# Causal zeros in an attention stage: mask matmuls on the transposed scores, or GpSimd's affine select on the probabilities

## The edit

The mask matmul is dropped. After the exponentials of a head, GpSimd writes zeros into the two diagonal blocks of the probabilities in place (128 partitions x 256 float32) where the key's index is above the query's. The weighted sums wait for these selects instead of the exponentials. GpSimd's order becomes: selects of the first three heads of a group, the split of the maxima of the group three ahead, the select of the fourth head. The last key tile (64 keys, `last_scores`) keeps its mask matmul.

```diff
+        s_keep = sem("s_causal")
...
-                nc.tensor.matmul(o[:, LATER:512], kk[:, g, 0:P], q[:, head, :], start=False, stop=False, skip_group_check=True)
-
-                own = o[:, 0:2 * LATER].rearrange("p (t c) -> p t c", t=2)[:, :, 0:P]
-                nc.tensor.matmul(own, identb[:, :], spread(hideT, 1, 2), start=False, stop=True, skip_group_check=True).then_inc(s_kk, 1)
+                nc.tensor.matmul(o[:, LATER:512], kk[:, g, 0:P], q[:, head, :], start=False, stop=True, skip_group_check=True).then_inc(s_kk, 1)
...
-                pe.wait_ge(s_exp, place[("head", GQ * g + GQ - 1)] + 1)
+                pe.wait_ge(s_keep, GQ * g + GQ)
...
         def _(pool):
-
-            for g in range(KV):
+            select = nc.gpsimd.affine_select
+
+            def max_parts(g):
...
+            def causal(head):
+                pool.wait_ge(s_exp, place[("head", head)] + 1)
+                own = prob[:, (head // (2 * GQ)) % 2, head % (2 * GQ), 0:2 * LATER].rearrange("p (t c) -> p t c", t=2)[:, :, 0:P]
+                select(own, own, [[0, 2], [1, P]], ALU.is_ge, 0.0, base=0, channel_multiplier=-1).then_inc(s_keep, 1)
+
+            for g in range(-AHEAD, KV):
+                if g >= 0:
+                    for h in range(GQ - 1):
+                        causal(GQ * g + h)
+                if g + AHEAD < KV:
+                    max_parts(g + AHEAD)
+                if g >= 0:
+                    causal(GQ * g + GQ - 1)
```

## The computation

```python
qg = q.reshape(B, HKV, G, S, dk)                       # S = 320, G = 4
scores = jnp.einsum('bhgqd,bhkd->bhgqk', qg, k) / jnp.sqrt(jnp.float32(dk))
mask = jnp.triu(jnp.full((S, S), jnp.finfo(jnp.float32).min), 1)
attn = jax.nn.softmax(scores + mask, axis=-1)
out = jnp.einsum('bhgqk,bhkd->bhgqd', attn, v)
```

## Where the time went without the edit

| | |
|---|---|
| time, median of 3 runs | 194.14 us (193.87 to 194.25) |
| profiled execution: its time, and the span of its slowest core | 194.07 us, 192.5 us |
| spans of cores 0 to 7 | 192.5, 192.2, 182.8, 182.6, 181.6, 182.3, 190.8, 191.8 us |
| granted TensorE clock of cores 0 to 7 (mean) | 0.87, 0.87, 0.963, 0.959, 0.981, 0.981, 0.879, 0.879 |
| busy, slowest core: TensorE, VectorE, ScalarE, GpSimd | 145.4, 121.0, 112.0, 32.8 us |
| mask matmuls of the heads (L840) | 32, 9.8 us busy |
| exponentials of the heads (L953) | 32, 18.8 us busy |

### One profiled run, no edit

The page is one execution under the profiler, slowest core; times in us unless marked ns, Lnnn a source line. Parts: engine busy times, 40 slices in busy tenths (PEclk is TensorE's granted clock), DMA queues, the critical chain, the costliest instruction groups (busy, mean ns, idle before and its releaser), DMA issues. The chain is left out here.

```text
span 192.5 us, 3212 instructions; the slowest of 8 cores (181.6 to 192.5 us)
## 1 busy us (share of the span) xinstructions
PE 145.4 (76%) x1161; PEld 93.1 (48%) x1164; DVE 121.0 (63%) x270; ACT 112.0 (58%) x253; POOL 32.8 (17%) x109
## 2 busy tenths in 40 slices
PE   0000000799999889975989999989999899999992
PEld 0000000799988746763456455554534244445661
DVE  2999999950013547652898559685345877997511
ACT  4999991020211169764946478784866545987330
POOL 1000000000000500000121101110000158997800
PEclk9999999999999998886588888888888888888887
DMA  6899980000000599873903333335730000000102
GB/s 117 255 304 291 250 191 9 0 3 0 3 0 3 126 239 300 308 153 83 192 13 113 119 104 113 111 109 170 231 94 3 0 0 0 0 0 2 54 3 82
DMA packets 7743, 19.97 MB, mean 104 GB/s; under 512 B 880, under 2 KB 3888, under 8 KB 7248
## 3 DMA queue, kind: packets, MB, share of 16 engines
q1 hardware_dynamic: 6576, 15.58, 30.4%
q10 hardware_dynamic: 1152, 4.19, 7.3%
HBM read 18.25 MB, written 1.47 MB: 102 GB/s over the span
## 5 line engine op out<-in xcount | busy, mean ns | idle before, releaser
L481 PE MATMUL psK<-ssm_w,ssm_v 64*96 64x48 f32 x256 | 22.0, 358 | 34.8 <-DVE ssm_w L458 34.8
L481 PEld LDWEIGHTS psK<-ssm_w,ssm_v 64*96 64x96 f32 x256 | 21.8, 260 | 34.8 <-issue 34.8
L986 DVE TENSOR_REDUCE mx<-psP 128x2 f32<-128x512 f32 (+2 forms) x40 | 23.5, 606 | 13.3 <-PE psP L810 7.4
L953 ACT ACTIVATE prob<-psS 128x512 f32<-128x512 f32 x32 | 18.8, 601 | 11.6 <-PE psS L840 11.4
L1089 ACT ACTIVATE w_signs<-w_stage 128x1024 bf16<-128x1024 f32 x16 | 16.8, 1050 | 7.9 <-PEq L554 3.5
L1095 ACT ACTIVATE w_stage<-w_stage 128x1024 f32<-128x1024 f32 x16 | 16.9, 1059 | 0.3
L271 ACT COPY ssm_kt<-psK 96x480 f32<-96x480 f32 (+1 forms) x6 | 2.8, 502 | 24.4 <-PE psK L481 24.4
L709 PE MATMUL psP<-sb_wo,att 128*128 128x512 f32 (+1 forms) x32 | 14.1, 712 | 0.0
L1053 POOL CAST mh<-mx 128x8 bf16<-128x8 f32 x8 | 1.5, 189 | 56.1 <-DVE mx L986 56.1
L837 PE MATMUL psS<-heads_q,heads_k 128*128 128x320 bf16 x32 | 10.8, 338 | 0.0
L628 POOL MEMSET ln_power<- 128x3 f32 x1 | 0.1, 100 | 62.0 <-POOLq L144 62.0
(11 more groups left out here) (213 smaller groups left out, 331.2 us busy)
## 6 DMA issues: line engine op xcount, KB each, us to landing
w_stage<-in_w SPq DMA_DIRECT2D x8, 512.0 KB, 10.6
w_stage<-in_w ACTq DMA_DIRECT2D x8, 512.0 KB, 3.8
heads_q<-in_padding SPq DMA_DIRECT2D x1, 1920.0 KB, 23.3
sb_wq<-in_wq SPq DMA_DIRECT2D x1, 1024.0 KB, 9.3
sb_wo<-in_wo SPq DMA_DIRECT2D x1, 1024.0 KB, 16.3
b_rows<-in_b SPq DMA_DIRECT2D x1, 1024.0 KB, 6.6
rope<-in_rope SPq DMA_DIRECT2D x1, 640.0 KB, 7.8
q_rows<-rope_parts SPq DMA_DIRECT2D x4, 160.0 KB, 3.3
```

What stands on the lines that cost most here:

```text
L481: mm = nc.tensor.matmul(products(t, b)[:, r - r0], V[rows, part, :, :, r].rearrange("p j e -> p (j e)"), W[rows, part, :, r::STEP].rearran ...
L953: nc.scalar.activation(prob[:, (g // 2) % 2, i % (2 * GQ), :], o[:, :], ACT.Exp, scale=DK ** -0.5).then_inc(s_exp, 1)
L986: done(nc.vector.tensor_reduce(to, of, AX.X, ALU.max, negate=True), n)
```

## Measured

New time over old: 0.9877, so faster.

The changed kernel takes 191.62 us (median of 4 runs, 191.05 to 192.26) against 194.00 us for the kernel before (4 runs, 193.79 to 194.25). The ratio is 0.9877 with a 95% interval of 0.9843 to 0.9912: 2.4 us faster.

A forecast was written before the change was run, and what follows sets the result against it. TensorE was taken to set the attention's pace on the slowest core. About 20 masks at 0.13 us take 2.6 us off, and the added GpSimd selects delay nothing, giving 191.5 us, within 189.2 to 194.3 us.

The forecast's parts named there:

- masks worth 2.6 us: TensorE in the attention: about 20 mask matmuls taken away save 0.13 us each, 2.6 us off; all 32 would be 4.2 us.
- selects that cost nothing: 32 added GpSimd selects, 0.7 us allowed each: up to 1.1 us one fits ahead of the split and delays nothing.
- about 20 of the 32 masks: Masks counted as gain, because TensorE waits in the last group and has little room at the turn of the maxima.
- an idle 1.00 us at 141.62: Last group, no maxima left to make: TensorE waits for ScalarE's exponentials, so a missing mask only lengthens a wait.
- the wait at the turn that the forecast named: Turn of the maxima, starting at 105.08: where VectorE and GpSimd set this step, a faster TensorE waits.
- the weighted sums stand later in the loop and find the zeros written: Weighted sums after the selects: they come late enough in the loop that the selects delay nothing.
- The rival with slow selects: Selects of 1.3 us or more delay split and turn about 1 us in five groups, final sums 1 us: 197.5 us; slower 0.15.
- estimated at 0.4 us from the multiply-add: GpSimd select of 256 elements: half the elements of a 512-element multiply-add at 724 ns give 0.4 us; 0.7 us allowed.

## Looking back

### Why the prediction was right, and where two of its terms were off

The forecast was 191.5 us, from masks worth 2.6 us and selects that cost nothing. Measured was 191.62 us, 2.4 us less than before. The direction, the size and the main mechanism held. That the two times meet within 0.2 us is luck: two terms were wrong and nearly cancelled.

The score stretch is again the time from the first to the last score matmul on cores granted 0.81.

The main cause: each mask matmul held TensorE for 0.13 us from its start to the next start, and TensorE sets the pace of the attention: before the change its matmuls waited once in the 41.96 us of the score stretch, for 0.51 us. With an unused matmul of the same size put back for the 20 heads of the first five groups, and everything else as changed, 2.2 of the 2.4 us came back (score stretch 39.56 to 41.75 us), and the first four groups took their old lengths to 0.01 us. That run also rules out, for those groups, the rival that the exponentials' earlier start is the gain; for the last three no run separates the two. The Trainium skill, "TensorE: Matmul & The Clock Gate" (section "Wait — 56ns, not 53.3ns?"), gives the distance of back-to-back matmuls as their columns divided by the clock, plus about 2.5 ns at 2.4 GHz; 256 columns at 0.81 of that clock come to an estimate of 0.13 us by it, and the trace's 0.13 us agrees.

The step "about 20 of the 32 masks" was too low. With masks and selects both gone, the score stretch fell from 41.96 to 38.71 us, so the 31 masks in it were worth 3.25 us, 25 times 0.13 us. The first five groups gave 2.46 us (0.12 us a mask, close to its price). The last three, where I counted nothing, still gave 0.79 us. Half of that came from the eighth group, the one that I gave as the reason: from head to head it took 1.43, 2.10 and 1.71 us before, and 1.30, 1.97 and 1.58 us without masks, the full 0.13 us each time. I had read an idle 1.00 us at 141.62, ended by ScalarE's exponentials, as a wait of TensorE. It is a row of weight loads (PEld), which the profile counts apart from matmuls (PE); in the kernel before, matmuls of the output projection run right up to the score matmul:

```profile
140.41 1.28 PE L709 MATMUL psP<-sb_wo,att 128*64 128x512 f32 x4
141.62 0.27 PE L836 MATMUL psS<-heads_q,heads_k 128*128 128x192 bf16 x1
```

So there was no wait to lengthen, and in the eighth group too a mask was TensorE's time. Most of what the other masks did not bring went into waits in the sixth and the seventh group. In the sixth, TensorE's wait for GpSimd's split of the row maxima, ahead of the matmuls that turn them, grew from 0.51 to 0.77 us; this is the wait at the turn that the forecast named, and the groups before it have none at 0.81. In the seventh, two new waits came, 0.11 us for exponentials of the last key tile and 0.25 us before the eighth group's first scores (ended by exponentials on seven cores, by the transfer of the maxima, after 0.27 us, on the slowest). The first line is from the kernel before, the others are from the changed kernel:

```profile
129.11 0.23 PE L825 MATMUL psP<-identb,mh 128*4 128x128 bf16 x1 [0.51 <-POOL mh L1057]
```
```profile
127.52 0.23 PE L826 MATMUL psP<-identb,mh 128*4 128x128 bf16 x1 [0.77 <-POOL mh L1056]
...
134.41 0.27 PE L837 MATMUL psS<-heads_q,heads_k 128*128 128x192 bf16 x1 [0.27 <-DMA heads_q<-mT]
```

The step "the weighted sums stand later in the loop and find the zeros written" failed in one group of eight. The forecast checked the selects of a group's first three heads, which stand ahead of the split in GpSimd's order, but the fourth head's select stands behind the split, and the split waits for VectorE's reductions. The fourth is the only group in which the last reduction comes behind two reciprocals and a split still follows it: there the select was ready 2.4 us after its exponentials, and TensorE stood idle for 0.77 us. The whole cost of the selects was 0.85 us: without them the score stretch took 38.71 us instead of 39.56 us, and with that one select moved ahead of the split it took 38.72 us, 190.98 us in all. So 3.25 us gained less 0.85 us lost is the 2.4 us that was measured.

The rival with slow selects did not come: a select took 407 ns, as estimated at 0.4 us from the multiply-add on the same engine, and the split was not delayed by the three selects ahead of it.

### What to carry to other kernels

Price a matmul that is taken away by the distance of its start to the next start, and count it group by group along the stage. Look for waits in the rows of the matmuls themselves: idle time of the weight loads is none, as long as matmuls run beside it. When work moves to an idle engine that runs in order, look for each new piece at what stands ahead of it in that queue and what that waits for; busy shares (24% for GpSimd here) hide it. A piece that is ready sooner than the wait ahead of it belongs before that wait: one moved instruction was worth a third of the change again (0.85 of 2.4 us in the score stretch).

### What the runs showed of the hardware

The cost of the late select depends on the granted clock. With the masks kept and the selects added, the fifth group grew from 5.45 to 5.89 us on the cores at 0.81, but from 4.70 to 6.06 us on those at 1.00, where TensorE waited 1.3 us for that select:

```profile
PE psW L865 <- POOL prob L1064: 1.3, 1, 1.3
```

A faster TensorE comes sooner to zeros whose time VectorE and GpSimd also set: counted from the first score matmul, TensorE was ready for that weighted sum after 20.25 us at 1.00 and 23.37 us at 0.81, 3.12 us apart, and went on with the zeros written after 21.54 and 23.74 us, only 2.20 us apart.

Which cores are granted 1.00 in the attention changes from run to run: cores 2 to 5 in the profile of the kernel before, none in that of the changed kernel, and cores 0, 1, 6 and 7 with one select moved, whose cores spanned

```profile
core 0: 180.4 us, clock 0.981
core 1: 178.4 us, clock 0.979
core 2: 188.2 us, clock 0.880
core 3: 188.9 us, clock 0.874
core 4: 187.3 us, clock 0.880
core 5: 189.2 us, clock 0.870
core 6: 179.4 us, clock 0.977
core 7: 181.4 us, clock 0.978
```

They come in pairs of neighbours, and within one die both levels occur at once. In each of these profiles the slowest core was one at 0.81, so the comparisons are made between such cores; at 1.00 the score stretch was 36.53 us before and 34.41 us with the select moved (35.12 us on core 7, where the eighth group's first scores waited 1.21 us for the transfer of the maxima).
